# First image's front laid out anew: when rough scores, the second image's projections and softplus run

**Trace summary.** The page is one execution under the profiler, slowest core; times in us unless marked ns, Lnnn a source line. Parts: engine busy times, 40 slices in busy tenths (PEclk is TensorE's granted clock), DMA queues, the critical chain, the costliest instruction groups (busy, mean ns, idle before and its releaser), DMA issues. The chain is left out here.

```text
span 1483.1 us, 11541 instructions; the slowest of 8 cores (1467.2 to 1483.1 us)
## 1 busy us (share of the span) xinstructions
PE 1113.1 (75%) x3563; PEld 344.7 (23%) x3563; DVE 1135.0 (77%) x1271; ACT 532.1 (36%) x747; POOL 706.0 (48%) x359
## 2 busy tenths in 40 slices
PE   5999999917899899688549797456556656579886
PEld 2333322301122122122214342011111111233341
DVE  1745672267899899999878675899999997859573
ACT  2223444344566554555101431233333333002330
POOL 1000000037888778775405530888888883007420
PEclk9899999968999999789679798799889989776797
DMA  5000000399676886754600000897897740000000
GB/s 154 1 1 8 8 12 11 80 250 246 158 173 149 209 189 164 173 141 123 223 0 1 0 1 0 213 254 185 192 239 169 169 115 1 0 1 0 0 1 21
DMA packets 45965, 149.71 MB, mean 101 GB/s; under 512 B 9104, under 2 KB 9104, under 8 KB 45776
## 3 DMA queue, kind: packets, MB, share of 16 engines
q1 hardware_dynamic: 40816, 145.96, 39.5%
q10 hardware_dynamic: 5088, 3.02, 0.9%
HBM read 128.93 MB, written 18.40 MB: 99 GB/s over the span
## 5 line engine op out<-in xcount | busy, mean ns | idle before, releaser
L1475 POOL TENSOR_TENSOR arena<-arena 128x1024 f32<-128x1024 f32 x192 | 446.0, 2355 | 95.2 <-POOLq L2149 44.6
L1174 PE MATMUL ps<-arena,later_pack 128*32 128x512 f32 x768 | 351.6, 642 | 150.5 <-DVE arena L1405 98.9
L1391 DVE TENSOR_TENSOR_SCAN ps<-ps,arena 128x512 f32<-128x512 f32 (+1 forms) x224 | 361.8, 1621 | 26.3 <-ACT ps L1321 20.9
L1321 ACT ACTIVATE ps<-arena,later_pack 128x512 f32<-128x512 f32 (+1 forms) x288 | 234.5, 831 | 347.9 <-DVE arena L1405 285.2
L1405 DVE TENSOR_TENSOR arena<-ps,arena 128x512 f32<-128x512 f32 (+1 forms) x224 | 187.2, 863 | 0.0
L1034 DVE TENSOR_REDUCE arena<-ps 128x1 bf16<-128x512 f32 x192 | 120.8, 687 | 81.9 <-PE ps L721 81.1
L1174 PEld LDWEIGHTS ps<-arena,later_pack 128*32 128x32 f32 x768 | 70.5, 115 | 426.6 <-issue 391.5
L754 PE MATMUL ps<-arena 64*128 64x512 f32 x384 | 120.1, 657 | 46.9 <-ACT arena L944 24.9
L944 ACT ACTIVATE arena<-ps 128x512 f32<-128x512 f32 x192 | 103.8, 593 | 132.0 <-PE ps L754 120.5
L1491 POOL TENSOR_TENSOR arena<-arena 128x1024 f32<-128x1024 f32 x40 | 94.0, 2351 | 62.8 <-DVE arena L1391 59.7
L666 POOL TENSOR_TENSOR XN<-XN,X 128x512 f32<-128x512 f32 (+1 forms) x8 | 10.1, 1266 | 221.8 <-DMA X<-softmax_denominators 221.7
(11 more groups left out here) (184 smaller groups left out, 1304.3 us busy)
## 6 DMA issues: line engine op xcount, KB each, us to landing
arena<-scan_dt SPq DMA_DIRECT2D x96, 512.0 KB, 5.9
arena<-scan_dtu SPq DMA_DIRECT2D x96, 512.0 KB, 7.6
arena<-scan_bc SPq DMA_DIRECT2D x32, 512.0 KB, 10.4
scan_dt<-arena SPq DMA_DIRECT2D x8, 512.0 KB, 7.2
scan_dtu<-arena SPq DMA_DIRECT2D x8, 512.0 KB, 10.8
scan_dt<-arena SPq DMA_DIRECT2D x8, 256.0 KB
scan_dtu<-arena SPq DMA_DIRECT2D x8, 256.0 KB, 11.1
XN<-arena SPq DMA_DIRECT2D x24, 64.0 KB, 2.4
```

The costliest lines, as they stand in the source:

```text
L1174: mm = nc.tensor.matmul(ps[3][32 * q:32 * q + 32, HALF * h:HALF * h + HALF], sel_y[:, r, :], step[:, i % NBUF, HALF * h:HALF * h + HALF], ...
L1321: nc.scalar.activation(decay_place(i, p, last), dt_slots[i // 2 % dt_ring][:, cols], ACT.Exp, scale=v_na[:, at:at + 1]).then_inc(m_da, 1)
L1391: nc.vector.tensor_tensor_scan(h, rate[:, way], h_in[:, o], first if p else 0.0, ALU.mult, ALU.add).then_inc(m_h, 1)
L1475: pool.tensor_tensor(step[:, i % NBUF, :], du_slots[i // 2 % du_ring], Bb[2 * (k // 2) + f], ALU.mult).then_inc(m_bu, 1)
```

**Starting point.**

| what | value |
|---|---|
| time, median of 3 | 1485.59 us (1481.48 to 1490.18) |
| the profiled execution's own time | 1484.91 us |
| span of its slowest core, the one shown | 1483.1 us |
| spans of the eight cores | 1467.2 to 1483.1 us |
| busy of the whole span: TensorE, VectorE, ScalarE, GpSimd | 75%, 77%, 36%, 48% |
| TensorE busy, 75 to 250 us | 162.05 of 175 us |
| VectorE busy, 75 to 250 us | 97.45 of 175 us |
| VectorE busy, 262 to 290 us | 4.58 of 28 us |
| VectorE busy, 290 to 320 us | 19.85 of 30 us |
| keep_clock matmuls of the front (`L1159`) | 75, busy 18.9 us |

**Reference program.**

```python
# layer 0: attention, 6 heads of 32
qkv = einsum('bnc,oc->bno', xt, qkv_w)
attn = softmax(einsum('bhnd,bhmd->bhnm', q, k) * SCALE, axis=-1)
out = einsum('bhnm,bhmd->bhnd', attn, v)
out = einsum('bnc,oc->bno', out, proj_w) + proj_b

# layer 1: four-way selective scan
xs = _cross_scan(x)                                        # rows, columns, both reversed
x_dbl = einsum('bkdl,kcd->bkcl', xs, x_proj_weight)        # -> dts, Bs, Cs
dts = einsum('bkrl,kdr->bkdl', dts, dt_projs_weight)
dt = softplus(dts + dt_projs_bias[None, :, :, None])
# h = h * exp(dt * A) + (dt * u) * B ;  y = h . C  along 1024 steps
```

**Patch.**

- Rough scores begin at place 12 and run three to a place through 43, then two through 71. Before they ran from place 14, two and three to a place, then four to a place from 28 through 67. The last 40 of the 192 now stand at places 80 to 83 and 92 to 107, behind the last unit.
- Units start at place 28 (30 before). Of the second image's twelve q/k projections, four stand ahead of the units, five between them and three behind (80 to 82); its four value projections all stand behind (86, 92, 93, 101). Its last two `max_rows` are at 87 and 111.
- The `keep_clock` matmuls of the tail (38, 9 and 18) are gone.
- Softplus of the first image: ScalarE's copy of the linear part to SBUF is dropped. VectorE clamps from psum, ScalarE does exp and log for each block at once, and VectorE takes the maximum with a second read of psum. Psum rings for dt become three blocks (two before).
- The transposed copy `XT` moves from ScalarE to VectorE, some tiles of the second image move in SBUF, psum banks are dealt anew, and three waits of SyncE's queue ahead of the loads for the scan are dropped.

```diff
         def plan(image):
             p = Plan(image)
             if p.whole:
-                p.norm = {0: 0, 12: 1}
-                p.project = {8 + n: n for n in range(12)} | {31 + n + n // 10: 12 + n for n in range(12)}
-                p.values = {20 + v: v for v in range(4)} | {44 + v: 4 + v for v in range(4)}
-                p.rough = {hs: [] for hs in range(14, 68)}
-                for i in range(2 * PAIRS * 32):
-                    hs = 14 + i // 2 if i < 20 else 24 + (i - 20) // 3 if i < 32 else 28 + (i - 32) // 4
-                    p.rough[hs].append((i // 32, i % 32))
-                p.max_rows = {29: 0, 41: 1, 48: 2, 54: 3, 62: 4, 70: 5}
-                p.unit = [30 + u for u in range(16 * PAIRS)]
+                p.norm = {0: 0, 9: 1}
+                p.project = {8 + n: n for n in range(12)} | {24 + n: 12 + n for n in range(4)}
+                p.project |= {33 + 3 * n: 16 + n for n in range(5)} | {80: 21, 81: 22, 82: 23}
+                p.values = {20 + v: v for v in range(4)} | {86: 4, 92: 5, 93: 6, 101: 7}
+                p.rough = {hs: [] for hs in range(120)}
+                i = 0
+                for hs, n in ROUGH_SLOTS:
+                    for _ in range(n):
+                        p.rough[hs].append((i // 32, i % 32))
+                        i += 1
+                assert i == 2 * PAIRS * 32
+                p.max_rows = {24: 0, 35: 1, 47: 2, 63: 3, 87: 4, 111: 5}
+                p.unit = [28 + u for u in range(16 * PAIRS)]
                 p.exp_lag = 0
-                p.dt_apart, p.dt_clamp, p.dt_exp, p.dt_banks = 2, 3, 5, (0, 1)
+                p.dt_apart, p.dt_clamp, p.dt_exp, p.dt_banks = 2, 1, 2, (0, 2, 1)
+                p.dt_max = 4
                 p.stored, p.scaled = 2, 5
...
-                p.turned_at, p.lowered_at, p.stores_at = (11, 12), (11, 12, 14, 15), (5, 11, 15, 18)
-                p.first_dt = 16
-                p.out_banks, p.low_banks = (3, 3, 0, 1), (0, 1, 2, 3)
-                p.first_half = [77, 81]
-                p.out = 86
+                p.turned_at, p.lowered_at, p.stores_at = (11, 12), (11, 12, 13, 15), (5, 11, 14, 18)
+                p.copied = 1
+                p.first_dt = 14
+                p.out_banks, p.low_banks = (6, 6, 0, 1), (0, 1, 2, 4)
+                p.first_half = [75, 79]
+                p.out = 84
...
+        ROUGH_SLOTS = [(hs, 3) for hs in range(12, 44)] + [(hs, 2) for hs in range(44, 72)]
+        ROUGH_SLOTS += [(hs, 2) for hs in range(80, 84)] + [(hs, n) for hs, n in
+                                                            zip(range(92, 101), (1, 2, 3, 2, 2, 2, 3, 3, 2))]
+        ROUGH_SLOTS += [(hs, 2) for hs in range(102, 108)]
...
@@ front_pe
-                if p.whole and hs == p.out:
-                    pe.wait_ge(a_e, 96)
-                    keep_clock(38, bank(4))
...
                 if hs == p.out + p.mean_at:
-                    if p.whole:
-                        keep_clock(9, bank(4))
                     norm_pe(pe, p.source_norm)
-                    if p.whole:
-                        keep_clock(18, bank(4))
...
+                for pair, r in p.rough.get(hs, ()) if tail else ():
+                    rough(pair, r)
...
@@ front_act
-                if hs - p.out in p.turned_at:
+                if not p.whole and hs - p.out in p.turned_at:
...
-                    if hs == p.dt_at[u] + 2:
+                    if not p.whole and hs == p.dt_at[u] + 2:
                         act.wait_ge(m_dtp, u + 1)
                         nc.scalar.activation(TT[:, u, :], dt_bank(p, u), ACT.Identity,
                                              bias=v_dtb[:, u:u + 1]).then_inc(m_lin, 1)
...
                         nc.scalar.activation(DT[:, u, :], DT[:, u, :], ACT.Exp).then_inc(m_e, 1)
-                        if p.whole and u == 2:
-                            setup_act(act, 0, range(3))
+                        if p.whole:
+                            setup_act(act, 0, (u,))
...
@@ front_dve
+                if p.whole and hs - p.out in p.turned_at:
+                    c = p.turned_at.index(hs - p.out)
+                    dve.wait_ge(g_xn, p.sourced)
+                    dve.wait_ge(f_x, 32)
+                    nc.vector.tensor_copy(XT[:, c, :].rearrange("p (w h) -> p w h", h=H),
+                                          XN[:, c, :].rearrange("p (h w) -> p w h", w=W)).then_inc(m_t, 1)
                 for u in range(6):
                     if hs == p.dt_at[u] + p.dt_clamp:
-                        dve.wait_ge(m_lin, u + 1)
+                        if p.whole:
+                            dve.wait_ge(m_dtp, u + 1)
+                        else:
+                            dve.wait_ge(m_lin, u + 1)
                         nc.vector.tensor_scalar(DT[:, u, :], dt_bank(p, u), v_dtb[:, u:u + 1], SOFTPLUS_LINEAR,
                                                 ALU.add, ALU.min).then_inc(m_cl, 1)
-                if p.whole and hs == p.dt_at[2] + 8:
-                    setup_dve(dve, 0, range(3))
+                    if p.whole and hs == p.dt_at[u] + p.dt_max:
+                        dve.wait_ge(m_ln, u + 1)
+                        nc.vector.scalar_tensor_tensor(DT[:, u, :], dt_bank(p, u), v_dtb[:, u:u + 1], DT[:, u, :],
+                                                       ALU.add, ALU.max).then_inc(m_dt, 1)
+                        if by_vector(0, u):
+                            scaled(nc.vector, 0, u)
+                if tail:
+                    row_maxima(hs - 1)
```

More of the change, by code:

```diff
@@ L348, in build @@
         assert used[0] <= at_front
+        XI1 = area([2, L])
+        staged = area([sum(words_of(shape) for _, shape in STAGED_PARTS)])
+        assert used[0] <= at_front
         used[0] = front_end
         WORK[0] = working()
+        used[0] = at_front + 9 * L
+        XN1 = area([2, L])
         MXH = area([2 * HEADS * NCH, 2], BF16)
         MX = area([2 * HEADS * NCH], BF16)
-        XI1 = area([2, L])
-        XN1 = area([2, L])
-        staged = area([sum(words_of(shape) for _, shape in STAGED_PARTS)])
+        assert used[0] <= at_front + 12 * L
         mask_f, selhead_f = parts("staged_pack", staged)
@@ L426, in build @@
         f_out = sem("front_all_in_dram")
+        ROUGH_SLOTS = [(hs, 3) for hs in range(12, 44)] + [(hs, 2) for hs in range(44, 72)]
+        ROUGH_SLOTS += [(hs, 2) for hs in range(80, 84)] + [(hs, n) for hs, n in
+                                                            zip(range(92, 101), (1, 2, 3, 2, 2, 2, 3, 3, 2))]
+        ROUGH_SLOTS += [(hs, 2) for hs in range(102, 108)]
+        IN_SIX = sum(n for hs, n in ROUGH_SLOTS if hs <= 101)
+        assert IN_SIX % 2 == 0
         def plan(image):
@@ L463, in plan @@
                 p.first_dt = 24
+                p.copied = 2
                 p.out_banks, p.low_banks = (0, 1, 2, 0), (0, 1, 2, 0)
@@ L481, in build @@
         PLANS = [plan(0), plan(1)]
-        TABLES = 79
+        TABLES = 77
         def copies_of(n):
@@ L506, in rough_bank, with project_bank, values_bank @@
         def rough_bank(i):
-            return bank((3, 7)[i % 2])
+            return bank((6 if i >= IN_SIX else 3, 7)[i % 2])
+        def project_bank(n):
+            return bank(n % 3 if n < 12 else {12: 4, 13: 5, 14: 4, 15: 5, 21: 1, 22: 4, 23: 5}.get(n, 6))
+        def values_bank(v):
+            return bank(v % 3 if v < 4 else (6, 4, 5, 6)[v - 4])
         def score_bank(p, u, e):
@@ L680, in project @@
                 pe.wait_ge(g_xn, 2 * (image + 1))
-                if n >= 13:
+                if n >= 21:
+                    pe.wait_ge(a_e, 94 + n - 21)
+                elif n >= 16:
                     pe.wait_ge(a_qkc, copies_of(n - 1))
+                    pe.wait_ge(a_rc, 4 * begun(p.max_rows, hs))
+                elif n >= 14:
+                    pe.wait_ge(a_qkc, copies_of(n - 2))
                 elif 3 <= n < 12:
                     pe.wait_ge(a_qkc, copies_of(n - 3))
-                if image:
-                    pe.wait_ge(a_rc, 4 * begun(p.max_rows, hs))
                 for c, m in enumerate(CT):
-                    mm = nc.tensor.matmul(bank(6 if image else n % 3), (w_q, w_k)[k][0:m, c, t, :],
+                    mm = nc.tensor.matmul(project_bank(n), (w_q, w_k)[k][0:m, c, t, :],
                                           IMAGE_NORMED[image][0:m, c, HALF * h:HALF * h + HALF],
@@ L696, in values @@
                     pe.wait_ge(a_qkc, copies_of(9 + v))
+                elif v == 3:
+                    pe.wait_ge(a_vc, 1)
                 elif v == 4:
-                    pe.wait_ge(a_qkc, copies_of(23))
-                else:
-                    pe.wait_ge(a_vc, 1 if v == 3 else v)
-                if v >= 4:
+                    pe.wait_ge(a_x, 2)
+                elif v < 7:
+                    pe.wait_ge(a_qkc, copies_of(17 + v))
+                else:
+                    pe.wait_ge(a_vc, 5)
                     pe.wait_ge(a_rc, 4 * begun(p.max_rows, hs))
@@ L704, in values @@
```

(49 more changed lines are left out.)

**Forecast.** TensorE was taken to bound the front until the last head sums at 257.6 us, with a 66 us tail through all engines behind. 33 us gained less 12 us of tail left 21: 1485.6 - 21 = 1464.6, rounded to 1464 us, range 1452 to 1477.

**After the run.** Run time stayed within half a per cent, up by 0.45%.

The changed kernel takes 1493.26 us (median of 20 runs) against 1486.51 us for the kernel before (20 runs): a ratio of 1.0045, with a 95% interval of 1.0031 to 1.0060. It is slower by 6.7 us, where 21 us of gain were forecast. The ratio leaves out one run of the changed kernel (1525.79 us), in which one die ran at a lower clock.

What follows compares the result with a forecast made beforehand.

Steps and rivals of the forecast that it cites:

- The work that leaves the first stretch: TensorE before the last head sums: rough scores and projections move out, so these sums end some 33 us earlier, near 225 us.
- A rough score was priced at a quarter of what four cost a unit: First stretch: units take 3.12 us with four, 2.07 without, so 0.26 us each; 40 moved scores are 10.5 us.
- The 7 us that were forecast ahead of the first unit: Before the first unit: rough scores alone ran at VectorE's 0.69 us maximum; projections now fill the stretch, saving 7 us.
- Its empty places swallow the projections, in place of the dropped keep_clock matmuls: Tail behind the last head sums: TensorE's empty places there take in the moved projections where fillers stood; no separate size given.
- The growth of the tail: From the last head sums to the barrier: in-order queues and row maxima lengthen it about 12 us, from 66 to 78.
- ScalarE's copies ahead of the norm's square and write: Tail, ScalarE's in-order queue: the second image's copies stand ahead of the norm's square and normalised write, costing 6 us.
- 20 maxima between clamps and products: Tail from the first dt block on, VectorE the bound: about 20 row maxima of 0.69 us add 14 us.
- What the finer softplus gave back: Tail from the first dt block on: the finer softplus returns some 8 us of the 14 us of row maxima.
- The pass through to the end: Behind the barrier: the scan is the same and starts on the same data, so the net 21 us reaches the end.
- The way to end slower that was named: Tail: TensorE waits for maxima behind VectorE's waits, growth over 40 us, about 1495 us; slower by over 0.5% had chance 0.04.

**Why the prediction was wrong.**

The prediction said 1464 us, 21 us faster; measured were 1493.26 us, 6.7 us slower. The main cause is TensorE's clock, which the prediction left out. In two stretches of the front, from 80 us to between 93 and 110 us and in the tail behind the last unit, the changed kernel is granted the lower level (0.50) where the one before had the upper (1.00). With matmuls that compute nothing put into TensorE's waits in both stretches, and no other work edited, the changed kernel took 1461.26 us, 32 us less, and the forecast gain was there (ratio 0.9844 to the kernel before). Either set of these fillers alone was enough to make it faster than the kernel before (1474.29 and 1477.82 us against 1488.87 us). The page before had a hint: its tail held 65 keep_clock matmuls, and a clock of 1.00 up to 300 us.

- **The work that leaves the first stretch: forecast 33 us, measured 25.2 us** (last head sums at 232.6 us in place of 257.8, mean of eight cores). The step that failed took a stretch full of projections to run at the clock that the profile showed elsewhere. Three rough scores a place share two psum banks, so the third waits 0.6 to 0.8 us for a VectorE maximum of 0.69 us, place after place from 32 us on. At about 63 us the clock falls to 0.50, and on the core that ended last it is back at 1.00 only from about 107 us, with waits of 0.2 to 0.9 us for maxima going on up to 104 us. With three fillers in each of those waits the head sums end at 216.5 us: the fall costs 16.1 us. Two cores of one execution, alike up to 60 us, one falling and one not, end 18.7 us apart.
- **The same term had its parts wrong as well, and two errors partly cancelled.** With the clock held, the head sums end 41.3 us earlier, 8 us more than forecast. A rough score was priced at a quarter of what four cost a unit, 0.26 us. But two cost 0.13 us together (2.20 us a unit against 2.07 without), three 0.45 and four 1.05. The kernel before has 38 units with four, 40 us; the changed one has 16 with three and 28 with two, 11 us. This is an estimate from these rows, 29 us where 10.5 were forecast. With six projections out from between the units at 2.0 us each (5.13 - 3.12) and four value projections at 2.0 us, it comes to 49 us; from the first head sums to the last the stretch got 51.1 us shorter with both fillers. The 7 us that were forecast ahead of the first unit did not come. With both fillers the part ahead of the first head sums is 9.5 us longer than before, with three more projections of the second image standing in it, and without fillers 24.0 us longer.
- **"Its empty places swallow the projections, in place of the dropped keep_clock matmuls": the step that weighs most.** The sum was off by 27 us at the barrier, and 19 of them arose in the tail. The fillers were counted as idle work to be replaced. The moved work does not stand where TensorE waits: it waits 2.8 us for the norm's square, 2.5 us for a maximum that stands behind VectorE's transposed copy, and 1.4 us for a maximum behind the clamps of the dt blocks. At the lower level the low-rank projection and the dt blocks take nearly twice as long (3.78 us a block in place of 1.98). Taking the fillers out of the kernel before, with all else in its old place, cost 12.5 us by itself (1501.33 against 1488.87 us); giving the changed kernel fillers there, with the early ones in place, gave back 13.0 us (1474.29 to 1461.26 us) and 15.0 us of tail (101.0 to 86.0). Tried without the early ones they brought it from 1493.26 to 1477.82 us, of which about a third belongs to three cores that happened not to fall early.
- **The growth of the tail: forecast 12 us, measured 31.1 us** (100.4 us in place of 69.3). Of that 14.4 us are the clock and 16.7 us remain with the clock held (86.0 against 69.3). This remainder is the mechanism that was forecast, moved work on in-order queues, 4 to 5 us larger than forecast. ScalarE's copies ahead of the norm's square and write were put at 6 us. With both fillers the square starts 3.3 us after its input is there (at once in the kernel before), behind the copies of the row maxima, and the write 2.9 us after, behind copies of value projections. That is 6 us. For 20 maxima between clamps and products the sum had 14 us. Shortened by 0.47 us each, with the clock held, these 20 (9 us in all) and the 20 ahead of them gave 5.3 us of tail, so not all of them stood on its path. What the finer softplus gave back was not measured by itself.
- **The pass through to the end was right:** the barrier came 5.9 us later, the time 6.7 us.
- **The way to end slower that was named**, an interlock of the queues that makes the tail grow by over 40 us, is in the trace in small (the 2.5 us wait above) but is not what happened, although the 1495 us that were put to it came near the measured time. The clock was not named at all.

The trace agrees with a rule of the Trainium skill, "TensorE: Matmul & The Clock Gate", section "A second HAM failure mode: psum-queue depth-cycling": a kernel that cycles through psum banks can leave TensorE idle for moments between groups of matmuls often enough that its clock swings between its two levels. Here the cycle is two banks for three rough scores, and TensorE was busy for 24.46 of the 30 us ahead of the fall. How many such waits it takes is not shown: the kernel before, busy for 29.0 of the same 30 us and waiting for maxima only from 58.5 us on, fell at the same time. Nor do the instructions fix which core falls: in two executions of kernels that have the changed kernel's front unedited up to there, three and four cores of eight did not fall. Why exactly those is open.

**What to carry to other kernels.**

Before work is moved or a filler is dropped, read the granted clock beside TensorE's busy time, stage by stage, and ask what the clock will be after the change: a high busy share at 0.50 hides that the same matmuls can take little more than half as long at 1.00 (3.78 and 1.98 us for a dt block here). Moved work replaces a filler only if it stands in the queue where the engine waits. Where three results share two psum banks, the wait for the third is small each time and can still cost the clock. A filler in the wait was the remedy here, and a run with the filler alone tells what the clock costs; more banks or another order within the place were not tried. The price of one piece of work, read from a stretch that holds several, need not be the price of taking one away: four rough scores added 1.05 us to a unit, two added 0.13.

**What the runs showed of the hardware that was not expected.**

- The first fall came behind short waits alone: none of TensorE's from 32 to 60 us in the changed kernel is longer than 0.79 us, and at about 63 us the clock went from 1.00 to 0.50 (on seven of the eight cores between 60 and 64 us). In the kernel before it fell between 60 and 64 us on all eight, with TensorE busy for 29.0 of the 30 us ahead (core 0) and its first such wait at 58.5 us.
- The same instructions with the same busy time to the hundredth (24.46 of 30 us) led to 0.50 on one core and 1.00 on another of one execution.
- Once down, it stayed down at high busy shares: in the changed kernel TensorE was busy for 44.92 of the 50 us from 60 to 110 us at a mean of 0.56, with waits of 0.2 to 0.9 us going on up to 104 us. In the kernel before, whose row of such waits ended at 74 us, the clock was back between 77 and 80 us.
- With VectorE's maxima in the tail shortened, the mean of TensorE's granted clock there was 0.72 in place of 0.65 (one execution of each), with TensorE's own work unchanged.
